# K written in runs of 8 elements, V loaded in eight pieces per tile, and P split into its halves on VectorE

## The edit

K takes Q's layout in SBUF (block, head, token: runs of 8 contiguous elements per head in place of single elements 16 apart). So that the keys of a block stand in the order head, token, each V tile is loaded by eight DMAs, one per token position, each filling every eighth partition; the mask for K follows. ACT's exponentials also write their row sums (`accum_out`), and VectorE's reduction goes. VectorE writes the high half of P straight from exponential times reciprocal, and the low half with four fused operations, one per block; ACT's copy and GpSimd's subtraction go. Some tokens of the schedule move.

```diff
-                put(hb - 8 + ts, ("XRL", ts))
+                put(hb - 12 + ts, ("XRL", ts))
...
-    put(ho + 20, ("RM",))
-    put(ho + 21, ("RT3",))
-    put(ho + 24, ("G", 0), ("G", 1))
+    put(ho + 30, ("RM",))
+    put(ho + 31, ("RT3",))
+    put(ho + 33, ("G", 0), ("G", 1))
...
-        q_v = qk[:, 0:16384].rearrange("p (l b h j) -> p l b h j", l=2, b=64, h=16)
-        k_v = qk[:, 16384:32768].rearrange("p (l b j h) -> p l b j h", l=2, b=64, h=16)
+        qk_v = qk[:].rearrange("p (w l b h j) -> p w l b h j", w=2, l=2, b=64, h=16)
...
         def qk_head(w, l, head):
-            return q_v[0:64, l, :, head, :] if w == 0 else k_v[0:64, l, :, :, head]
+            return qk_v[0:64, w, l, :, head, :]
...
-                    src = bass.AP(svt.tensor, t * 262144, [[128, 128], [16384, 16], [1, 128]])
-                    E.dma_start(out=vpv[:, 2048 * ts:2048 * ts + 2048].rearrange("p (v x) -> p v x", v=16),
-                                in_=src).then_inc(s_vl[ts], 16)
+                    for j in range(8):
+                        src = bass.AP(svt.tensor, t * 262144 + 2048 * j, [[128, 16], [16384, 16], [1, 128]])
+                        E.dma_start(out=vpv[j:j + 121:8, 2048 * ts:2048 * ts + 2048].rearrange(
+                            "p (v x) -> p v x", v=16), in_=src).then_inc(s_vl[ts], 16)
...
-                elif kind == "AT":
-                    c, t = tok[1], tok[2]
-                    if 1 <= t < 17:
-                        n = 16 * c + t - 1
-                        E.wait_ge(a_ph, n + 1)
-                        E.tensor_tensor(phl[:, 1024 * (n % 2) + 512:1024 * (n % 2) + 1024],
-                                        e_sb[:, 512 * (n % 2):512 * (n % 2) + 512],
-                                        phl[:, 1024 * (n % 2):1024 * (n % 2) + 512], ALU.subtract).then_inc(g_pl, 1)
...
                     n = g - 2
-                    E.wait_ge(a_ph, n + 1)
-                    E.wait_ge(g_pl, n + 1)
+                    E.wait_ge(v_pl, n + 1)
...
                     E.wait_ge(a_e, g + 1)
-                    own(E.tensor_reduce(ats[:, s + 4:s + 8], e3, AX.X, ALU.add))
                     own(E.reciprocal(ats[:, s + 8:s + 12], ats[:, s + 4:s + 8]))
-                    E.tensor_tensor(e3, e3, ats[:, s + 8:s + 12].unsqueeze(2).broadcast_to([128, 4, 128]),
-                                    ALU.mult).then_inc(v_en, 1)
+                    if g >= 2:
+                        E.wait_ge(t_pt, g - 1)
+                    own(E.tensor_tensor(phl_v[:, g % 2, 0, :, :], e3,
+                                        ats[:, s + 8:s + 12].unsqueeze(2).broadcast_to([128, 4, 128]), ALU.mult))
+                    for b in range(4):
+                        ins = E.scalar_tensor_tensor(phl_v[:, g % 2, 1, b, :], e3[:, b, :], ats[:, s + 8 + b:s + 9 + b],
+                                                     phl_v[:, g % 2, 0, b, :], ALU.mult, ALU.subtract)
+                    ins.then_inc(v_pl, 1)
...
-                if 1 <= t < 17:
-                    n = g - 1
-                    E.wait_ge(v_en, n + 1)
-                    if n >= 2:
-                        E.wait_ge(t_pt, n - 1)
-                    E.copy(phl[:, 1024 * (n % 2):1024 * (n % 2) + 512],
-                           e_sb[:, 512 * (n % 2):512 * (n % 2) + 512]).then_inc(a_ph, 1)
...
                     if g >= 2:
-                        E.wait_ge(g_pl, g - 1)
+                        E.wait_ge(v_pl, g - 1)
...
-                                           p4[:, 128 * b:128 * b + 128], AF.Exp, bias=ats[:, s + b:s + b + 1])
+                                           p4[:, 128 * b:128 * b + 128], AF.Exp, bias=ats[:, s + b:s + b + 1],
+                                           accum_out=ats[:, s + 4 + b:s + 5 + b])
...
-        mask[j0, 2] = np.where((pos // 16) % 8 == j0, 1.0, 0.0)
+        mask[j0, 2] = np.where(pos % 8 == j0, 1.0, 0.0)
```

More of the change, by code:

```diff
@@ L365, in build_nc @@
         a_e = sem("act_exp")
-        a_ph = sem("act_p_hi")
         a_o = sem("act_o_hi")
@@ L382, in build_nc @@
         v_mx = sem("dve_max")
-        v_en = sem("dve_e_norm")
+        v_pl = sem("dve_p_lo")
         v_pt = sem("dve_pt")
@@ L394, in build_nc @@
         g_lo = sem("pool_w_lo")
-        g_pl = sem("pool_p_lo")
         g_xb = sem("pool_bias_added")
@@ L554, in _ @@
                 elif kind == "BL":
-                    E.wait_ge(g_pl, 64)
+                    E.wait_ge(v_pl, 64)
                     E.dma_start(out=bias_sb[:], in_=biasb).then_inc(s_bl, 16)
@@ L791, in tick @@
                     if b == 0:
-                        E.wait_ge(s_vl[tt % 4], 16 * (tt // 4 + 1))
+                        E.wait_ge(s_vl[tt % 4], 128 * (tt // 4 + 1))
                     for s in range(4):
```

## What the kernel has to compute

```python
def reference(x, w_qkv, w_proj, b_proj, gate_weight, gate_bias, up_weights, down_weights, shared_up, shared_down):
    xn = _layernorm(x)                                   # x: (2, 8192, 1024)
    qkv = (xn @ w_qkv.T).reshape(b, n, 3, 16, 64)
    q, k, v = qkv[:, :, 0], qkv[:, :, 1], qkv[:, :, 2]
    attn = jnp.einsum('bnhd,bngd->bnhg', q, k) * 64 ** -0.5   # 16 x 16 heads, within one token
    attn = softmax(attn, axis=-1)
    o = jnp.einsum('bnhg,bngd->bnhd', attn, v)
    o = jnp.swapaxes(o, 1, 2).reshape(b, n, d)
    att = o @ w_proj.T + b_proj
    # router: top 2 of 8 experts; experts and a shared part with squared ReLU
    ffn = routed_experts(xn) + (relu(xn @ shared_up.T) ** 2) @ shared_down.T
    return x + att + ffn
```

## Baseline

| what | value |
|---|---|
| time, median of 3 (lowest to highest) | 2276.34 us (2274.78 to 2278.08) |
| profiled execution: its own time | 2274.39 us |
| span of the slowest core (of all cores) | 2272.8 us (2249.1 to 2272.8) |
| busy share of TensorE, VectorE, ACT, GpSimd | 88%, 43%, 39%, 45% |
| attention ticks of group 0 (240 to 335 us): TensorE, VectorE, ACT, GpSimd busy | 81.21, 74.89, 51.25, 49.59 us of 95 |
| L1278, ACT copy that makes the high half of P | x64, median 618 ns |
| L615, GpSimd subtraction that makes the low half of P | x64, median 1155 ns |
| TensorE waited at L821 for GpSimd L615 | 9.5 us, 8 times |
| L996, VectorE sum of the exponentials | x64, median 686 ns |
| V load L518: issue on the queue, and to landing | x16, median 387 ns; 10.9 us |

### Profiler output for the unedited kernel

One profiled execution on the slowest core, in us unless ns is written; L12 is line 12 of the kernel. 1 busy time (PEld: TensorE's weight loads), 2 busy tenths in 40 slices (PEclk: granted clock), 3 DMA queues, 4 the chain that ended last, 5 costly groups with the idle time before them and its releaser, 6 DMA issues.

```text
span 2272.8 us, 38884 instructions; the slowest of 8 cores (2249.1 to 2272.8 us)
## 1 busy us (share of the span) xinstructions
PE 1989.5 (88%) x14307; PEld 1089.4 (48%) x14426; DVE 974.6 (43%) x1222; ACT 896.6 (39%) x1279; POOL 1030.1 (45%) x617
## 2 busy tenths in 40 slices
PE   3976788668966897888799999999999999999998
PEld 1433443334423443443346556565565665656443
DVE  3356775678577857884502221111222111122443
ACT  2456555655565558552223322122332222222311
POOL 1452555345534555656553532333353333334664
PEclk9988899889988999999899999999999999999999
DMA  6584449444953587447784342643554355343598
GB/s 143 159 234 144 157 132 267 149 148 147 242 169 121 176 243 229 140 156 228 204 269 164 131 143 99 213 156 114 195 168 158 124 175 184 121 149 121 172 314 301
DMA packets 147130, 401.26 MB, mean 177 GB/s; under 512 B 53624, under 2 KB 53880, under 8 KB 144888
## 3 DMA queue, kind: packets, MB, share of 16 engines
q1 hardware_dynamic: 116272, 294.38, 42.6%
q0 software_dynamic: 30672, 104.38, 13.9%
HBM read 426.46 MB, written 102.24 MB: 233 GB/s over the span
## 4 chain that ended last, share of the span: by engine, by line
PE 55%; DVE 13%; ACT 10%; issue 10%; DMA 8%; POOL 2%; SPq 2%; DVEq 0%; ACTq 0%; POOLq 0%
PE p L673 18%; PE p L672 17%; PE p L674 17%; ACT qk L1254 2%; DMA wsf<-wblk 2%; ACT qk L1256 2%; DMA rwu<-sru,widx 2%; DVE e_sb L998 2%; PE p L767 2%; ACT wb L1215 2%; DVE qk L951 1%; DVE ats L978 1%; SPq L476 1%; DVE ats L996 1%; POOL wb L604 1%
## 5 line engine op out<-in xcount | busy, mean ns | idle before, releaser
L604 POOL TENSOR_TENSOR wb<-wsf,wb 128x1024 bf16<-128x1024 f32 x256 | 570.9, 2234 | 801.4 <-ACT wb L1215 800.9
L1215 ACT CAST wb<-wsf 128x1024 bf16<-128x1024 f32 x256 | 274.7, 1076 | 227.7 <-DMA wsf<-wblk 125.6
L672 PE MATMUL p<-xgT,rwu 128*128 128x128 bf16 x1248 | 211.0, 219 | 7.3 <-DMA rwu<-sru,widx 7.3
L674 PE MATMUL p<-xgT,rwu 128*128 128x128 bf16 x1248 | 211.0, 219 | 0.0
L673 PE MATMUL p<-xgT,rwu 128*128 128x128 bf16 x1248 | 211.0, 219 | 0.0
L672 PE MATMUL p<-xaT,wb 128*128 128x512 bf16 x512 | 205.2, 401 | 1.7 <-POOL wb L604 0.8
L673 PE MATMUL p<-xaT,wb 128*128 128x512 bf16 x512 | 204.5, 399 | 0.0
L674 PE MATMUL p<-xaT,wb 128*128 128x512 bf16 x512 | 202.7, 396 | 0.0
L672 PE MATMUL p<-xrT,wb 128*128 128x512 bf16 x512 | 196.5, 384 | 5.2 <-DMA xrT<-sxT 5.2
L672 PE MATMUL p<-wb,hT 128*128 128x512 bf16 x487 | 186.5, 383 | 13.7 <-POOL wb L604 13.0
L673 PE MATMUL p<-xrT,wb 128*128 128x512 bf16 x512 | 196.6, 384 | 0.0
(11 more groups left out here) (184 smaller groups left out, 4191.0 us busy)
## 6 DMA issues: line engine op xcount, KB each, us to landing
wsf<-wblk SPq DMA_DIRECT2D x256, 512.0 KB, 5.6
ysc<-yst SPq DMA_DIRECT2D x39, 512.0 KB, 2.9
wsf<-wru SPq DMA_DIRECT2D x32, 512.0 KB, 5.9
sru<-spl POOLq DMA_DIRECT2D x32, 512.0 KB, 8.5
wsf<-wrd SPq DMA_DIRECT2D x32, 512.0 KB, 4.9
srd<-spl POOLq DMA_DIRECT2D x32, 512.0 KB, 7.8
xa<-x_att SPq DMA_DIRECT2D x16, 512.0 KB, 6.8
xa<-x_res SPq DMA_DIRECT2D x16, 512.0 KB, 6.4
```

The source lines that it names most:

```text
L604: E.tensor_tensor(tile[:, o + 1024:o + 2048], wslot(q), tile[:, o:o + 1024], ALU.subtract).then_inc(g_lo, 1)
L672: E.matmul(dst, a_h, b_h, start=first, stop=False)
L674: return E.matmul(dst, a_l, b_h, start=False, stop=stop)
L1215: E.copy(tile[:, o:o + 1024], wslot(q)).then_inc(a_hi, 1)
```

## A guess before measuring

K evictions on ACT and VectorE, one after the other, were taken to set the K steps' beat, VectorE to be the ticks' busiest helper. Terms -87 - 5 + 14 - 5 + 4 = -79 us gave 2197 us, range 2160 to 2240.

## On the chip

Change in run time: -3.6%.

| | before | after |
|---|---|---|
| time, median of 4 (lowest to highest) | 2275.56 us (2274.17 to 2278.08) | 2193.3 us (2192.16 to 2194.71) |
| ratio | | 0.9638 (95% interval 0.9621 to 0.9654) |
| span of the slowest core | 2272.8 us | 2192.0 us |

The forecast was 2197 us, in a range of 2160 to 2240. The later runs stood on chips on which the kernel before took 2269.5 us (median of six) and 2268.1 us (median of six), so ratios are the better measure between tables.

A forecast was written before the change was run, and what follows sets the result against it.

The forecast's parts named there:

- The steps that compute K: K steps of each four-tile group: cheap K evictions save 3 x 29 = 87 us in three stretches, perhaps 5 in the fourth.
- The forecast's stretches of 90 us: K stretches of the first three groups: predicted to fall from about 89 us to 60, with DMA work alone 48 us.
- V in eight transfers: Added V-load issues, 0.39 us each, 28 per group, in stretches near the DMA limit: +4 us.
- The attention ticks: Ticks during the V steps: VectorE, busiest helper, adds 0.3 us for 48 ticks, +14 us, less 5.
- The accumulating exponentials: ACT's exponentials in the attention ticks, also writing row sums: predicted to grow by a few tenths of a us.
- The slower case: VectorE operations wait for GpSimd, split V loads delay weights, K stretches DMA-bound at 80 us: about 2310 us; chance of slower 0.06.

## Afterwards

### Why the prediction was right in its time, and where it was not

The kernel became faster because K's evictions became cheap. K was written to SBUF element by element, 32 bytes apart, in 2.34 us per 64x512 instruction (median); in runs of 8 the same instruction takes 0.59 us on ACT and 0.69 us on VectorE. With this layout alone, and the V loads that it needs, the kernel took 2161 us where the one before took 2269.5 on the same chip, which is 4.8% against the 3.6% of the whole change.

**The steps that compute K, -87 us for the first three groups and -5 for the fourth: held.** From a group's eighth Q eviction to its last K eviction, these stretches shrank by 30.8, 30.3, 30.5 and 3.8 us, 95.4 in sum. The reason held too: ACT and VectorE in turn set the beat. With ACT's half alone made cheap, the first three fell from 82 to 68 us; with both, to 51. TensorE, busy 54 of 90 us before and 49 of 51 after, was granted a clock of 0.94 to 0.97 in place of 0.80 to 0.82. The DMA engines, at 0.88 to 0.98, may be the next limit; no run tests that.

**The end of these steps: missed.** The first attention scores wait for the last four K evictions, two on ACT and then two on VectorE. From the start of the first of the four to the scores passed 9.6 us before and 2.9 with the layout alone. The forecast's stretches of 90 us reached up to these scores, and it put them at 60 us; measured to there, they came to about 54. The layout alone took 22.7 us off the three V stretches, each from a group's last K eviction to the next group's first Q eviction, with 16 attention ticks in it (from 103 to 105 us down to 95 to 97), though the pace of the attention ticks in them stayed at 5.3 us, and 5 us off the start of the up-projection. The trace before showed part of it, TensorE's wait for the last K eviction in four places:

```profile
PE p L672 <- DVE qk L951: 18.0, 4, 5.6
```

**V in eight transfers, +4 us: too small.** With one transfer per tile in the changed kernel the four stretches of Q steps were 9 us shorter in sum on the same chip, 12.5 us against the trace of the whole change. The forecast took the 0.39 us of a whole-tile issue for each of the small ones; they took 0.63 us in the median, in a queue that loads the weights as well.

**The attention ticks, +14 - 5 us: the step that failed.** The forecast lengthened a tick by what VectorE gains in work, 0.3 us: a sum of 0.69 us goes, the multiply stays at 1.7 us, and four fused operations add 1.1. VectorE's work per tick did grow by 0.37 us in the V stretches (from 4.37 to 4.74, mean over the eight cores), but out of two errors that cancel. The multiply fell from 1.79 to 0.70 us, and the four fused operations took 2.23 us: 1.14 when GpSimd is idle, and up to 4.8 beside its subtractions. VectorE's wait for GpSimd, 1.1 us per tick, had only moved from the multiply to them. And the tick grew by more than VectorE's work, from 5.32 us with the layout alone to 6.06, as VectorE also sat idle 0.37 us longer in each. Maximum, exponentials, multiply, halves and the next maximum now stand in one loop, where the old copy and subtraction, on ACT and GpSimd, had run beside it. TensorE's clock in the V stretches was 0.93 to 0.98 with the layout alone and 0.86 to 0.92 with the whole change (means over the cores); whether that costs time or only follows from TensorE's idle time, no run separates.

The accumulating exponentials were taken for a small loss and are a gain. With layout and row sums from ACT but P's high and low bf16 halves made as before by ACT and GpSimd, the kernel took 2124 to 2128 us and the V stretches 87 to 91; with the halves on VectorE as well they were 105 to 109. So P's halves on VectorE cost 55 us in the three V stretches and, together with the moved router steps, 7 in the up-projection; the row sums from ACT gave 22 and 4.5. Against the layout alone the new ticks cost 32.4 us in the V stretches, where the forecast had 9 for all of it. That the V stretches of the whole change are 9.7 us longer than those before, near these 9, is chance: the 22.7 us gained at their start hide the rest.

**The moved xrT loads: not in the sum.** They took a wait of 5.4 us away; the stretch with it was about 4 us shorter, and the whole time shows no difference beyond its interval.

The forecast of -79 us met -82 because the gain it missed behind the K steps (about 28 us) and the costs it undersized in the ticks and the V loads (about 23 + 8 us) are nearly equal. The forecast of the K steps was earned; the agreement of the sum was luck. The slower case was also added up wrongly: 1.5 us for 64 ticks, 10 us for each of four groups and 10 us of gain for each of three K stretches come to 2276 + 96 + 40 - 30 = 2382 us, not to the 2310 that it gives.

What stays open is how the cost of P's halves divides. Against the kernel with layout and row sums alone, VectorE's work per tick grew by 1.62 us (3.12 to 4.74), of which 1.14 are the four operations themselves and the rest, about 0.5, more waiting for GpSimd, and the tick by 1.20 (4.86 to 6.06); no run has the operations without the waits. The moved places of the router's steps were not tried alone either.

### What to carry to other kernels

An eviction with 2-byte elements scattered 32 bytes apart can cost over three times one with 16-byte runs; look for a wide gap between minimum and maximum of one instruction form, and move the scatter to the matching operand's load if that is cheap. Work that sits beside a cross-engine loop costs little on an otherwise slow engine; before moving it into the loop's engine, count its time when nothing holds it up, its waits for GpSimd and how often the loop turns. When a change bundles several parts, its total can hide one that should be left out: here layout and row sums without P's halves gave 6.2% where the bundle gave 3.6%.

### What had not been expected of the hardware

- The same VectorE multiply of 128x512 took 1.70 us in the median with a VectorE sum before it, and 0.69 us with the sum taken from ACT. Each multiply that overlapped no GpSimd instruction took 0.69 us in both kernels; those over 0.8 us, 35 of 64 and 21 of 64, all overlapped one, and the longest took 4.0 and 4.2 us.
- Reading ACT's accumulator is an instruction of its own in the trace, 0.20 us behind each 0.37 us exponential of 128x128.
- A DMA issue of 16 partitions took longer on the queue (median 0.63 us, up to 4.25) than one of 128 partitions (0.38 us).
